# Graph kernel, one core: the first row of product one in two halves of 256 nodes, column 0 of product two in half blocks, column 1 ahead of row 2

## The diff under test

Row 0 of product 1 is computed in two halves of 256 nodes. Each half ("A0", rows named 16 and 17) takes eight loads from a second copy of row 0 in HBM, laid out so that a load of 1 MB holds 256 nodes against 1024 of the summed-over nodes; a load takes 8 matmuls of 256 columns and needs y1 of two blocks. Each half is projected and normalised by itself, which gives half of y2's block 0. Column 0 is used twice in half blocks of 0.5 MB ("D0": two of the four slices of 128), once for each half, ten of the first set in front of the second half row. Block (0,0) of product 2 is loaded by itself behind row 4. Column 1 stands in front of row 2 and no longer behind it. The plan counts half blocks accordingly.

```diff
+GROUPS_K = 8
+COVER, SINGLE_ROW = 10, 4
 FIRST = ((15, 16), (12, 15), (8, 12), (0, 8))
 
 US = {"double": 3.46, "single": 1.74, "block": 2.49, "landing": 2.2, "project": 0.6, "turn": 0.65, "gates": 1.55,
       "back": 0.45, "flush": 0.75, "norm": 3.6, "root": 0.5, "h": 0.8, "turned": 1.5, "reset": 0.5, "argument": 0.95,
       "update": 0.95, "keep": 0.95, "tanh": 0.5, "state": 0.95, "y3": 0.5, "halves": 1.0, "hop": 0.2, "begin": 9.0, "inputs": 8.0}
 NEVER = 1e9
...
     def run(self):
         todo = []
-        for r in range(NB):
-            column = [("D1", i, r - 1) for i in range(r + 1, NB) if r]
-            todo += column * (r == 1) + [("A1", r, k) for k in range(NB - 1, r - 1, -1)] + [("D1", r, r - 1)] * (r > 0)
-            todo += [("B", r, r)] + column * (r > 1)
+        halves = [[("D0", i, NB + h) for i in range(2, NB)] for h in range(2)]
+        first = [[("A0", NB + h, k) for k in range(GROUPS_K - 1, -1, -1)] for h in range(2)]
+        todo += first[0] + halves[0][:COVER] + first[1] + halves[0][COVER:] + halves[1]
+        for r in range(1, NB):
+            column = [("D1", i, r - 1) for i in range(r + 1, NB) if r > 1]
+            todo += column * (r == 2) + [("A1", r, k) for k in range(NB - 1, r - 1, -1)] + [("D1", r, r - 1), ("B", r, r)] + column * (r > 2)
+            todo += [("B", 0, 0)] * (r == SINGLE_ROW)
         for r in range(NB - 1, -1, -1):
...
             slot = self.loads[load]["slot"]
         else:
             slot = min(range(SLOTS), key=lambda s: (self.slot_free[s], s))
-            self.dma = max(self.dma, self.slot_free[slot] + US["landing"]) + US["block"]
+            self.dma = max(self.dma, self.slot_free[slot] + US["landing"]) + US["block"] * (0.5 if kind == "D0" else 1)
...
-                sp.dma_start(raw[:, slot, :, :].rearrange("p k b -> p (k b)"), blocks[row, k, :, :])\
-                    .then_inc(loaded[slot], 16)
+                to, of = raw[:, slot, :, :], None
+                if load["kind"] == "A0":
+                    of = first[HALF[row], k, :, :]
+                elif load["kind"] == "D0":
+                    kts = slice(2 * HALF[k], 2 * HALF[k] + 2)
+                    to, of = raw[:, slot, kts, :], blocks[row, 0, :, kts.start * B:kts.stop * B]
+                else:
+                    of = blocks[row, k, :, :]
+                sp.dma_start(to.rearrange("p k b -> p (k b)"), of).then_inc(loaded[slot], 16)
...
 
                 def add(product, side):
+                    if row in HALF:
+                        for s, to in enumerate(SIDES):
+                            half, sums = agg[to, HALF[row] * P:(HALF[row] + 1) * P], bank[side, s * P:(s + 1) * P]
+                            if (product, row) in touched:
+                                last = nc.vector.tensor_tensor(half, sums, half, ALU.add)
+                            else:
+                                last = nc.vector.tensor_copy(half, sums)
+                        return last
...
             def norm(row):
+                of, kts = pieces_of(row)
+                each = kts.stop - kts.start
+                x_row, x_dev, x_sq = x1[:, of, kts, :], dev[:, kts, :], sq[:, kts, :]
+                out_of = ps_x[:, :, kts.start // 2 * C:kts.stop // 2 * C]
...
                 opens, closes = u["opens"], GROUPS[g]["last"] == n
                 for p in products:
-                    operand(p, u["k"])
+                    operand(p, 2 * u["k"] if u["kind"] == "A0" else 0 if p == 1 and u["kind"] == "D0" else u["k"])
                 if opens and g >= BANKS:
                     pe.wait_ge(flushed, g - BANKS + 1)
                 if u["first"]:
                     pe.wait_ge(loaded[slot], 16 * (LOADS[u["load"]]["turn"] + 1))
-                for kt in range(KT):
+                if u["kind"] == "A0":
+
+                    halves = raw[:, slot, :, :].rearrange("p k b -> p (k b)").rearrange("p (j n) -> p j n", n=B // 2)
+                    for j in range(2 * KT):
+                        side = SIDES[j % 2]
+                        last = nc.tensor.matmul(bank[side, :B // 2], y13[:, 2 * u["k"] + j // KT, j % KT, :], halves[:, j, :],
+                                                start=opens and j < 2, stop=closes and j >= 2 * KT - 2)
+                    last.then_inc(used, 1)
+                    return
+                k, kts = pieces_of(u["k"])
+                for kt in range(kts.start, kts.stop):
                     moving = raw[:, slot, kt, :]
                     if len(products) == 2:
                         for half, side in enumerate((slice(0, C), slice(C, P))):
-                            last = nc.tensor.matmul(bank[side, :], (y13, y2)[half][:, u["k"], kt, :], moving,
-                                                    start=opens and kt == 0, stop=closes and kt == KT - 1)
+                            last = nc.tensor.matmul(bank[side, :], (y13, y2)[half][:, k, kt, :], moving,
+                                                    start=opens and kt == kts.start, stop=closes and kt == kts.stop - 1)
                     else:
...
         "blocks": blocks,
+        "first": lay(np.asarray(adj)[:B].reshape(2, B // 2, GROUPS_K, 2 * KT, P).transpose(0, 2, 4, 3, 1))
+        .reshape(2, GROUPS_K, P, KT * B),
 
```

More of the change, by code:

```diff
@@ L20 @@
 WEIGHTS_LOAD, WEIGHTS_ROW = 60, 4
+HALF = {NB: 0, NB + 1: 1}
+GROUPS_K = 8
+COVER, SINGLE_ROW = 10, 4
 FIRST = ((15, 16), (12, 15), (8, 12), (0, 8))
@@ L26 @@
 NEVER = 1e9
-PRODUCTS = {"A1": (1,), "D1": (1, 2), "B": (2,), "D3": (3, 2), "A3": (3,)}
+PRODUCTS = {"A0": (1,), "A1": (1,), "D0": (1, 2), "D1": (1, 2), "B": (2,), "D3": (3, 2), "A3": (3,)}
 class Plan:
@@ L51, in __init__ @@
         self.held = {}
-        self.left = Counter({(p, r): NB for p in (1, 2, 3) for r in range(NB)})
+        self.left = Counter({(p, r): 2 * NB for p in (1, 2, 3) for r in range(NB)})
+        self.left.update({(1, r): 2 * GROUPS_K for r in HALF})
         self.coming, self.steps, self.number = [], [], 0
@@ L89, in h @@
             def h(at):
-                self.later(at, "dve", "h", arg, US["h"], lambda at: self.known[2].update({arg: at}))
+                self.later(at, "dve", "h", arg, US["h"], lambda at: self.known[2].update({arg: at, (0 if arg == NB + 1 else arg): at}))
             self.later(after, "dve", "norm", arg, US["norm"], lambda at: self.later(at, "act", "root", arg, US["root"], h))
@@ L137, in ready @@
     def ready(self, kind, row, k):
-        second = self.known[2].get(k, NEVER) if kind in ("D1", "D3", "B") else 0.0
+        second = self.known[2].get(k, NEVER) if kind in ("D0", "D1", "D3", "B") else 0.0
         third = self.known[3].get(k, NEVER) if kind in ("D3", "A3") else 0.0
-        if any(p > 1 and self.left[p, row] == 1 for p in PRODUCTS[kind]) and self.issued <= len(self.gates) - SUMS:
+        if any(p > 1 and self.left[p, row] == 2 for p in PRODUCTS[kind]) and self.issued <= len(self.gates) - SUMS:
             return NEVER
@@ L165, in use @@
             first = True
-            self.loads.append({"block": (row, k), "slot": slot, "turn": self.slot_loads[slot], "after": self.slot_last[slot]})
+            self.loads.append({"kind": kind, "block": (row, k), "slot": slot, "turn": self.slot_loads[slot], "after": self.slot_last[slot]})
             self.slot_loads[slot] += 1
         for product in PRODUCTS[kind]:
-            self.left[product, row] -= 1
+            self.left[product, row] -= 1 if kind == "D0" else 2
             if not self.left[product, row]:
@@ L180, in use @@
         self.slot_last[slot] = len(self.uses)
-        self.free["pe"] = max(begin, self.free["pe"]) + US["double" if kind[0] == "D" else "single"]
+        self.free["pe"] = max(begin, self.free["pe"]) + US["double" if kind in ("D1", "D3") else "single"]
         self.slot_free[slot] = NEVER if hold else self.free["pe"]
@@ L224, in run, with build @@
             self.free["pe"] = min((x for x in waits if now < x < NEVER), default=now)
-def build(nc, blocks, x, consts_in_, staged_in, out):
+def build(nc, blocks, first, x, consts_in_, staged_in, out):
     f32 = mybir.dt.float32
@@ L294, in build, with turn_of, pieces_of @@
         SIDES = (slice(0, C), slice(C, P))
+        def turn_of(row):
+            return HALF[row] if row in HALF else row + 1
+        def pieces_of(row):
+            return (0, slice(2 * HALF[row], 2 * HALF[row] + 2)) if row in HALF else (row, slice(0, KT))
         def piece(ap, s):
@@ L413, in root @@
             def root(row):
-                act.wait_ge(e1_var, row + 1)
-                nc.scalar.activation(st[:, 3, :], st[:, 2, :], ACT.Sqrt).then_inc(e1_std, 1)
+                act.wait_ge(e1_var, turn_of(row) + 1)
+                kts = pieces_of(row)[1]
+                nc.scalar.activation(st[:, 3, kts], st[:, 2, kts], ACT.Sqrt).then_inc(e1_std, 1)
             def turned(e):
@@ L542, in add_other @@
                 def add_other(product, side, other):
+                    if row in HALF:
```

(39 more changed lines are left out.)

## What the kernel has to compute

```python
def _ggc(x, adj, W, wih, whh, bih, bhh):          # gated cell
    m = adj @ (x @ W)
    gi = m @ wih.T + bih
    gh = x @ whh.T + bhh
    i_r, i_z, i_n = jnp.split(gi, 3, axis=-1)
    h_r, h_z, h_n = jnp.split(gh, 3, axis=-1)
    r = jax.nn.sigmoid(i_r + h_r)
    z = jax.nn.sigmoid(i_z + h_z)
    n = jnp.tanh(i_n + r * h_n)
    return (1.0 - z) * n + z * x

h = jnp.maximum(_layernorm(x, axis=-1), 0.0)       # y1
x = x + (adj @ h) @ weight                         # product 1
h = jnp.maximum(_layernorm(x, axis=-1), 0.0)       # y2
h = relu(_ggc(h, adj, W1, ...))                    # product 2, gives y3
x = x + relu(_ggc(h, adj, W2, ...))                # product 3
```

## The kernel as it stood

| | |
|---|---|
| time, median of 3 runs | 1441.18 us (1439.96 to 1441.92) |
| profiled execution, own time | 1441.33 us |
| its span in the profile | 1439.6 us |
| TensorE busy | 1408.5 us, 98% |
| VectorE busy | 520.5 us, 36% |
| ScalarE busy | 102.9 us, 7% |
| DMA of blocks | 553.20 MB, 95.6% of 16 engines |
| granted TensorE clock | 0.999 |

### Profiler output for the unedited kernel

How to read it: one execution, slowest core, us unless ns; L and a number is a source line. 1 busy time by engine, 2 the same in 40 slices (tenths; PEclk the granted TensorE clock), 3 DMA queues, 4 the chain that set the end, 5 groups by cost and what they waited for, 6 DMA issues and landing times.

```text
span 1439.6 us, 16425 instructions
## 1 busy us (share of the span) xinstructions
PE 1408.5 (98%) x6884; PEld 477.5 (33%) x6884; DVE 520.5 (36%) x928; ACT 102.9 (7%) x251; POOL 0.2 (0%) x4
## 2 busy tenths in 40 slices
PE   5899999999999999999999999999999999999998
PEld 1233333333333333333333333333333333333332
DVE  6211222221312222233577633431422405010888
ACT  1000000000000000000032111110110101010133
POOL 0000000000000000000000000000000000000000
PEclk9999999999999999999999999999999999999999
DMA  9999999999999999999799999999999999978994
GB/s 391 421 421 421 420 421 421 421 421 380 422 384 355 420 394 362 374 378 347 296 386 422 421 422 420 407 362 397 381 357 422 356 415 366 417 284 302 412 421 160
DMA packets 78553, 554.25 MB, mean 385 GB/s; under 512 B 8720, under 2 KB 10896, under 8 KB 11408
## 3 DMA queue, kind: packets, MB, share of 16 engines
q1 hardware_dynamic: 78480, 553.20, 95.6%
HBM read 551.07 MB, written 2.10 MB: 384 GB/s over the span
## 4 chain that ended last, share of the span: by engine, by line
PE 94%; DMA 5%; DVE 0%; SPq 0%; issue 0%; DVEq 0%
PE acc L708 54%; PE acc L713 35%; DMA raw<-in_blocks 5%; PE ps L761 1%; PE ps L755 1%; PE ps L757 1%; PE ps L735 1%; PE ps L723 1%; PE ps L767 0%; SPq L388 0%; DVE zh L626 0%; SPq L379 0%; DVE n L609 0%; DVE n L632 0%; DVE h_new L637 0%
## 5 line engine op out<-in xcount | busy, mean ns | idle before, releaser
L708 PE MATMUL acc<-raw,y 128*64 128x512 f32 x3584 | 780.9, 593 | 1.9 <-DMA raw<-in_blocks 1.9
L713 PE MATMUL acc<-raw,y 128*64 128x512 f32 x2560 | 572.3, 596 | 22.1 <-DMA raw<-in_blocks 22.1
L708 PEld LDWEIGHTS acc<-raw,y 128*64 128x64 f32 x3584 | 255.2, 137 | 501.4 <-issue 497.3
L713 PEld LDWEIGHTS acc<-raw,y 128*64 128x64 f32 x2560 | 178.6, 137 | 380.4 <-issue 340.9
L539 DVE TENSOR_TENSOR part<-acc,part 64x512 f32<-64x512 f32 x186 | 127.5, 685 | 247.1 <-PE acc L713 227.8
L540 DVE COPY part<-acc 64x512 f32<-64x512 f32 x19 | 13.0, 684 | 335.0 <-PE acc L708 330.3
L548 DVE TENSOR_TENSOR part<-acc,part 64x512 f32<-64x512 f32 x178 | 123.1, 692 | 6.2
L557 DVE TENSOR_TENSOR part<-acc,part 128x512 f32<-128x512 f32 x91 | 63.0, 692 | 171.1 <-PE acc L708 171.1
L415 ACT ACTIVATE st<-st 128x4 f32<-128x4 f32 x16 | 3.3, 205 | 695.8 <-DVE st L593 695.8
L423 ACT COPY mt<-ps 64x256 f32<-64x256 f32 x32 | 11.8, 368 | 380.4 <-PE ps L735 377.3
L430 ACT ACTIVATE r<-ps,bias 128x256 f32<-128x256 f32 x32 | 15.2, 474 | 148.1 <-PE ps L757 148.1
(11 more groups left out here) (63 smaller groups left out, 270.7 us busy)
## 6 DMA issues: line engine op xcount, KB each, us to landing
raw<-in_blocks SPq DMA_DIRECT2D x523, 1024.0 KB, 10.8
out_x<-x1w SPq DMA_DIRECT2D x16, 128.0 KB, 9.3
x1w<-in_x SPq DMA_DIRECT2D x1, 1024.0 KB, 7.7
x1w<-in_x SPq DMA_DIRECT2D x1, 512.0 KB, 5.6
x1w<-in_x SPq DMA_DIRECT2D x1, 384.0 KB, 3.4
mt<-in_staged SPq DMA_DIRECT2D x1, 262.0 KB, 21.4
consts<-in_consts SPq DMA_DIRECT2D x1, 256.0 KB, 23.6
x1w<-in_x SPq DMA_DIRECT2D x1, 160.0 KB, 2.3
```

The costliest lines, as they stand in the source:

```text
L708: last = nc.tensor.matmul(bank[side, :], (y13, y2)[half][:, u["k"], kt, :], moving, start=opens and kt == 0, stop=closes and kt == KT - 1)
L713: last = nc.tensor.matmul(bank[side, :], (y13, y2)[half][:, u["k"], kt, :], moving, start=opens and kt < 2, stop=closes and kt >= KT - 2)
```

## Expected

TensorE, busy 98% of the span, loses time waiting for blocks: 18.2 us before (13.9 + 4.3), 14.3 after, up to the double ending row 3. Gain 3.9 us, so 1437.3 us, range 1434.0 to 1440.5.

## On the chip

The kernel needs nearly the same time, 0.19% more.

| | before | after |
|---|---|---|
| time, median of 19 runs each | 1441.18 us | 1444.42 us |
| ratio to before, 95% interval | | 1.0019 (1.0012 to 1.0026) |
| span of the profiled execution | 1439.6 us | 1441.6 us |
| TensorE busy | 1408.5 us | 1409.9 us |
| DMA of blocks | 553.20 MB | 554.25 MB |

The forecast was 3.9 us less; by the ratio, which goes by all 19 runs, it is 2.7 us more (3.2 between the medians).

A forecast was written before the change was run, and what follows sets the result against it.

The forecast's parts named there:

- The early famine of row 0: Before, TensorE loses 13.9 us from 12.38 to 62.96 us; changed, first half row ends near 37.9 us, 11.8 us lost.
- Behind it half doubles take 1.72 us for 1.24 us of transfer: Behind the first half row, half doubles take TensorE longer than their transfer, so the lead grows and covers the second.
- The other side: Half blocks land 0.25 us later each, 28 take 7 us more, famine behind row 3 grows: 1444 us; slower 0.06.
- famine of 4.3 us behind rows 1 and 2: Before, from 137.47 to 164.09 us, 13 singles are 22.3 us of work in 26.6; column 1 moved removes this.
- landing of 231.1 us: The 88th block, the double ending row 3, lands 27 blocks after the one at 164.09 us; 14.3 us lost in all.

## Afterwards

### Why the prediction was wrong

The kernel became slower, 1444.42 us for 1441.18, and the main cause is that the 28 half blocks of column 0 read 4 KB of every 8 KB in HBM, which the DMA moves more slowly. Between 40 and 100 us it fell from 421 to 382 GB/s, which is 5.6 us of transfer, and since TensorE runs out of blocks in row 1 (waits from 126.61 to 145.44 us), this delay came through to the end. With the same half blocks, the same number of transfers and the same order of work, but the halves laid dense in HBM, the kernel took 1438.25 us, and with two halves side by side in rows of 8 KB 1437.74. The other part of the change gains: the kernel before with column 1 moved in front of row 2, and nothing else changed, took 1437.23 us.

Point by point (a famine is a stretch in which TensorE waits for blocks, the lead is what has landed ahead of its use, and the double behind row 3 is the block that ends row 3 of product 1):

- **What bounds the kernel, right.** The forecast said that singles (1.72 us on TensorE, 2.48 us of transfer) drain the DMA's lead, that doubles refill it, and that what TensorE loses is settled where it last waits for blocks. The changed kernel lost 20.7 us up to the double behind row 3, 18.2 were lost before, and the difference of 2.5 us is about the difference of the times (2.7 us by the ratio).
- **The early famine of row 0, half right.** The forecast let the first half row wait for y1 until 30.9 us; it did. That TensorE's granted clock would fall to 1.2 GHz in this wait was not counted: 3.1 us more for the next five loads. It did not decide the time. With extra matmuls put into the wait the clock stayed up and the kernel took 1444.77 us, no less. The Trainium skill, in "TensorE: Matmul & The Clock Gate", part 1, says that an idle array falls back to 1.2 GHz and has to be busy for a while to come back; the trace agrees (granted 0.50 from 28 to 37 us, 1.00 behind).
- **The step that failed:** "Behind it half doubles take 1.72 us for 1.24 us of transfer". The 1.24 us was half of a whole block's 2.48; measured, the 28 transfers took 5.6 us more together, 0.20 us each. So column 0 did not give the lead that was counted on, and TensorE starved already in row 1, where the forecast saw no famine: 20.3 us were lost when column 1 began. The double behind row 3, where the forecast put the last wait, started at 237.46 us and not at 231.1: a loss of 20.7 us where 14.3 were forecast, and so 2.5 us more than before in place of 3.9 us less.
- **The other side was named, and mis-weighed.** The forecast's strongest way to a slower kernel was half blocks that land 0.25 us later each, with 1444 us; they landed 0.20 us later and the kernel took 1444.42. The 0.25 us came from no row, so that it lay so near is in part luck. Slower was given a chance of 6%, though no row showed what a half block costs; and the reason named, rows half as long, was mostly wrong: 33 of the 39 GB/s that were lost came back with rows just as short that lie dense.
- **Column 1 in front of row 2, right.** The forecast said that this removes the famine of 4.3 us behind rows 1 and 2. The kernel before with this move alone took 1437.23 us, ratio 0.9970 (0.9958 to 0.9981), 4.4 us less than before, and TensorE waited for no block behind column 0.
- **The halves of row 0, worth nothing so far.** With the halves in pairs at full rate and the clock kept up, the whole change took 1437.49 us, ratio 0.9968 (0.9956 to 0.9980), no different from the move of column 1 alone. The forecast's landing of 231.1 us for the block behind row 3 was then met (231.31), so the arithmetic held once its input was right. The forecast's own figures hinted at it: with the early famine left at its 13.9 us, the move alone gains 18.2 - 13.9 = 4.3 us, no less than the 3.9 of the whole change. The halves without the move of column 1 were not tried.

### What to carry to other kernels

A half-size load is not half the time: price it from a row that reads the same pattern, and if none does, give the unknown rate a real chance, most of all where the lead of the DMA queue is what the change lives on. When a block is to be used in parts, lay the parts dense in HBM. And where a change has two parts, cost them apart: here the cheap reordering alone gained 4.4 us, and with the elaborate part as first built the kernel was 2.7 us slower than before.

### What the runs showed of the hardware that was not expected

- Reading 4 KB of every 8 KB, over 1 MB of HBM for each half block, slowed the DMA: 382 GB/s between 40 and 100 us with whole blocks mixed in, 349 in the window from 80 to 90 us, against 415 for pieces of 4 KB that lie dense and 421 for rows of 8 KB. With the same gaps the number of transfers did not matter (14 of 1 MB: 381). The DMA's busy share was 1.01 to 1.03 in all of these windows, so that share does not tell a slow transfer from a fast one; only the GB/s beside it do. Why HBM or the path to it dislikes the pattern, these runs do not show.
- The Trainium skill, in "DMA: Bandwidth & Descriptors", section "Latency and other measured facts", says that rows at large power-of-two distances slow a copy between HBM tensors, and advises to pad them or to lay tiles out contiguously. Its distances begin at 512 KiB; here the distance was 8 KB, and the trace agrees with the advice: laying the halves out contiguously brought the rate back from 382 to 415 GB/s.
- In a wait of 8.5 us TensorE's granted clock fell from 1.00 to 0.50 (2.4 to 1.2 GHz), and the first 6 us of matmuls behind it ran at about half pace: five loads took 11.7 us, and 8.85 us where extra matmuls in the wait had kept the clock up.
